# Attention scores and the spread of 1/sum from float16 halves, the rope's row swap moved to DMA, zero fills and late loads spread over the units

## What was changed

Queries and keys are kept as two float16 halves: GpSimd makes cosine product and sum in place, ScalarE rounds the sum to the high half, GpSimd subtracts for the low half. The scores are three float16 products (high-high, high-low, low-high) in place of one in float32. The swap of neighbouring rows is two SBUF-to-SBUF DMAs per tensor and unit in place of VectorE's shuffle, and VectorE does the sine for all units. 1/sum is made by VectorE as before; GpSimd scales it and makes two halves, and TensorE spreads them by twice as many float16 products. For step 0 of a unit ScalarE copies both turned tiles in one instruction, and VectorE none. The loads of x for the last two batch rows, of ten experts' second weights, and the zero fill of the experts' rows are issued among the units.

```diff
--- before.py
+++ after.py
...
         raw = [sb(f"raw{m}", [128, S]) for m in range(2)]
         rot_s = [sb(f"rot_s{m}", [128, S]) for m in range(2)]
-        qk = sb("qk", [128, 2, 2, S])
+        qk = sb("qk", [128, 2, 2, 2, S], f16)
         p_sb = [[sb(f"p_sb{i}{a}", [128, (i + 1) * 128]) for a in range(2)] for i in range(QT)]
-        pt_sb = [sb(f"pt_sb{a}", [128, PT_BLOCKS, 128]) for a in range(2)]
+        pt_all = sb("pt_all", [128, 2, PT_BLOCKS, 128])
+        pt_sb = [pt_all[:, a, :, :] for a in range(2)]
         row_max = [sb(f"row_max{v}", [128, 2 * QT]) for v in range(2)]
         row_sum = [sb(f"row_sum{v}", [128, 2 * QT]) for v in range(2)]
         row_inv = sb("row_inv", [128, 2 * QT])
...
+        def copies_by_dve(steps):
+
+            return steps - (steps + QT - 1) // QT
...
-            for b in range(1, B):
-                load_x(b)
+            load_x(1)
...
-            for e in range(EARLY_EXPERT):
-                sp.dma_start(fw2[:, e, :], w12[e, :, F:2 * F]).then_inc(fw2_ld, 16)
-            sp.wait_ge(zeroed, 1)
-            for g in range(GROUPS):
-                sp.dma_start(xg[g][:, 0:E].bitcast(f16).rearrange("(n p) e -> p n e", p=128),
-                             zero.unsqueeze(1).broadcast_to([128, TILES, 2 * E])).then_inc(cleared, 16)
-                sp.dma_start(xg[g][:, E:ROW // 2], spare).then_inc(cleared, 16)
-            for e in range(1, NX):
+            def clear(g, part):
+
+                if part == 0:
+                    sp.wait_ge(zeroed, 1)
+                    sp.dma_start(xg[g][:, E:ROW // 2], spare).then_inc(cleared, 16)
+                some = range(part * 6, min(part * 6 + 6, TILES))
+                sp.dma_start(xg[g][some.start * 128:some.stop * 128, 0:E].bitcast(f16).rearrange("(n p) e -> p n e", p=128),
+                             zero.unsqueeze(1).broadcast_to([128, len(some), 2 * E])).then_inc(cleared, 16)
+
+            def swap(u, m):
+
+                sp.wait_ge(mid_free, JOB_DONE[("qk"[m], u)])
+                for p in range(2):
+                    sp.dma_start(rot_s[m][p:128:2, :], raw[m][1 - p:128:2, :]).then_inc(swapped[m], 16)
+
+            def next_expert(e):
+
                 sp.wait_ge(fw_hi, e)
...
+            for u in range(UNITS):
+                for m in range(2):
+                    swap(u, m)
+                if u in (2, 3):
+                    load_x(u)
+                if 4 <= u < 4 + EARLY_EXPERT:
+                    sp.dma_start(fw2[:, u - 4, :], w12[u - 4, :, F:2 * F]).then_inc(fw2_ld, 16)
+                if 3 <= u < 19:
+                    clear((u - 3) // 8, (u - 3) % 8)
+                if u % 2 == 1 and u >= 3 and u // 2 < NX:
+                    next_expert(u // 2)
...
                 if kind == "n":
                     pe.wait_ge(o_inv, job[1] + 1)
                     for i in range(QT):
-                        for a in range(2):
-                            last = mm(bank[0][a * 64:a * 64 + 64, i * 128:(i + 1) * 128],
-                                      row_inv[:, 2 * i + a:2 * i + a + 1].broadcast_to([128, DH]),
-                                      ident[:, :], start=True, stop=True)
+                        for part in range(2):
+                            for a in range(2):
+                                last = mm(bank[0][a * 64:a * 64 + 64, i * 128:(i + 1) * 128],
+                                          inv_parts[:, part, 2 * i + a:2 * i + a + 1].broadcast_to([128, DH]),
+                                          ident_h[:, :], start=part == 0, stop=part == 1, skip_group_check=True)
...
             def scores(u, i):
                 g = u * QT + i
                 if i == 0:
-                    pe.wait_ge(rot_sum, u * 2 + 2)
+                    pe.wait_ge(qk_lo_done, u * 2 + 2)
...
-                for a in range(2):
-                    rows = slice(a * 64, a * 64 + 64)
-                    mm(pair[i % 2][:, a, 0:n], qk[rows, u % 2, 0, i * 128:(i + 1) * 128], qk[rows, u % 2, 1, 0:n],
-                       start=True, stop=False, skip_group_check=True)
+                for k, (q_part, k_part) in enumerate(((0, 0), (0, 1), (1, 0))):
+                    for a in range(2):
+                        rows = slice(a * 64, a * 64 + 64)
+                        mm(pair[i % 2][:, a, 0:n], qk[rows, u % 2, 0, q_part, i * 128:(i + 1) * 128],
+                           qk[rows, u % 2, 1, k_part, 0:n], start=k == 0, stop=False, skip_group_check=True)
                 for a in range(2):
                     last = mm(pair[i % 2][:, a, n - 128:n], ident_b[:, :], future_b[:, :], start=False, stop=True, skip_group_check=True)
                 last.then_inc(score_mm, 1)
...
-                    if g:
-                        pe.wait_ge((pt_a, pt_b)[a], g)
+                    if g and (a == 0 or i == 1):
+                        pe.wait_ge(pt_a, g)
+                    elif g:
+                        pe.wait_ge(pt_b, copies_by_dve(g))
...
             def unscale(u, m):
                 n = 2 * u + m
                 if n >= 2:
-                    act.wait_ge(rot_sum, n - 1)
+                    act.wait_ge(qk_lo_done, n - 1)
                 elif n == 0:
                     act.wait_ge(bias_scaled, 1)
                 act.wait_ge(mid_ready, JOB_AT[("qk"[m], u)])
                 A(raw[m][:, :], bank[0][:, :], ACT.Identity, bias=bqk[:, m, u % HP:u % HP + 1],
                   scale=(-SCORE_SCALE / WS, 1.0 / WS)[m]).then_inc(mid_free, 1)
+
+            def qk_round(u, m):
+
+                act.wait_ge(rot_sum, u * 2 + m + 1)
+                if u >= 2:
+                    act.wait_ge(score_mm, (u - 1) * QT)
+                A(qk[:, u % 2, m, 0, :], raw[m][:, :], ACT.Copy).then_inc(qk_hi_done, 1)
...
             first_values(0)
+            qk_round(0, 0)
             first_values(2)
             unscale(1, 0)
+            qk_round(0, 1)
             first_values(4)
+            qk_round(1, 0)
             unscale(1, 1)
             first_values(6)
...
             def evacuate(g):
                 i = g % QT
-                act.wait_ge(pt_mm, g * 2 + 1)
+                act.wait_ge(pt_mm, g * 2 + (2 if i == 0 else 1))
+                if i == 0:
+                    A(pt_all[:, :, 0, :], turned[:, :, 0:128], ACT.Copy).then_inc(pt_a, 1)
+                    return
                 A(pt_sb[0][:, i:4 * i + 1:3, :], bank[2][:, 0:(i + 1) * 128].rearrange("p (j k) -> p j k", k=128), ACT.Copy).then_inc(pt_a, 1)
...
                 if i == 0 and u < UNITS:
                     exps(u, i)
+                if i == 3 and u + 2 < UNITS:
+                    qk_round(u + 2, 0)
+                if i == 1 and u + 1 < UNITS:
+                    qk_round(u + 1, 1)
...
+            def sine(u, m):
+
+                dve.wait_ge(swapped[m], 32 * (u + 1))
+                v.tensor_tensor(rot_s[m][:, :], rot_s[m][:, :], rope[:, 1, :], ALU.mult).then_inc(sin_done, 1)
...
-            rotate(0, 0)
+            sine(0, 0)
             qkv_low(2)
-            rotate(0, 1)
+            sine(0, 1)
             first_values(1)
             first_values(3)
+            v.tensor_scalar(ident_h[:, :], ident[:, :], 1.0 / INV, None, ALU.mult).then_inc(masks_here, 1)
+            sine(1, 0)
             first_values(5)
-            rotate(1, 1)
+            sine(1, 1)
             first_values(7)
...
             def evacuate(g):
                 i = g % QT
+                if i == 0:
+                    return
                 dve.wait_ge(pt_mm, g * 2 + 2)
...
@@ -901,8 +947,8 @@
 
                 dve.wait_ge(exp_done, u * 8 + 8)
                 if u:
-                    dve.wait_ge(mid_ready, JOB_AT[("n", u - 1)])
-                v.reciprocal(row_inv[:, :], row_sum[u % 2][:, :]).then_inc(o_inv, 1)
+                    dve.wait_ge(o_inv, u)
+                v.reciprocal(row_inv[:, :], row_sum[u % 2][:, :]).then_inc(inverted, 1)
...
-                if i % 2 == 1 and u + 2 < UNITS:
-                    rotate(u + 2, i // 2)
...
@@ -1130,6 +1174,8 @@
                     follow(b - 1, hp, i)
                 if b == B - 1 and hp == 0:
                     rows_of_first_group(i)
+                if i % 2 == 1 and u + 2 < UNITS:
+                    sine(u + 2, i // 2)
...
             def rotated(u, m):
 
                 n = 2 * u + m
-                pool.wait_ge(swapped, n + 1)
-                if u not in SIN_ON_DVE:
-                    g.tensor_tensor(rot_s[m][:, :], rot_s[m][:, :], rope[:, 1, :], ALU.mult).then_inc(sin_done, 1)
+                pool.wait_ge(swapped[m], 32 * (u + 1))
                 g.tensor_tensor(raw[m][:, :], raw[m][:, :], rope[:, 0, :], ALU.mult).then_inc(cos_done, 1)
-                if u >= 2:
-                    pool.wait_ge(score_mm, (u - 1) * QT)
                 pool.wait_ge(cos_done, n + 1)
-                if u in SIN_ON_DVE:
-                    pool.wait_ge(sin_dve, 2 * SIN_ON_DVE.index(u) + m + 1)
-                else:
-                    pool.wait_ge(sin_done, 2 * (u - 2) + m + 1)
```

(74 more changed lines are left out.)

## The program it belongs to

```python
def _layernorm(x, axis=-1, eps=1e-05):
    m = jnp.mean(x, axis=axis, keepdims=True)
    v = jnp.var(x, axis=axis, keepdims=True)
    return (x - m) / jnp.sqrt(v + eps)
...
        q = (x @ wq.T + bq).reshape(Bx, Sx, H, DK).transpose(0, 2, 1, 3)
        k = (x @ wk.T + bk).reshape(Bx, Sx, H, DK).transpose(0, 2, 1, 3)
        v = (x @ wv.T + bv).reshape(Bx, Sx, H, DV).transpose(0, 2, 1, 3)
        q, k = _rope(q, k)
        scores = jnp.einsum('bhqd,bhkd->bhqk', q, k)
        causal = jnp.triu(jnp.ones((Sx, Sx), dtype=bool), k=1)
        scores = jnp.where(causal[None, None], -jnp.inf, scores)
        attn = jax.nn.softmax(scores / math.sqrt(DK), axis=-1)
        out = jnp.einsum('bhqk,bhkd->bhqd', attn, v)
        out = out.transpose(0, 2, 1, 3).reshape(Bx, Sx, H * DV)
        return out @ wo.T + bo
...
        diff = x[:, :, None, :] - keys
        dist2 = jnp.sum(diff * diff, axis=-1)
        logits = -dist2 + jnp.einsum('bld,ed->ble', x, rw) + rb
        topv, topi = jax.lax.top_k(logits, TOP_K)
        w = jax.nn.softmax(topv, axis=-1)
        hidden = jax.nn.gelu(jnp.einsum('bld,efd->blef', x, w1) + b1, approximate=False)
        exp_out = jnp.einsum('blef,edf->bled', hidden, w2) + b2
        sel = jnp.take_along_axis(exp_out, topi[..., None], axis=2)
        return jnp.sum(w[..., None] * sel, axis=2)
...
    h = _layernorm(x, axis=-1) * (1 + ca) + sa
    x = x + ga * _L0_attn_ref(h, ...)
    h = _layernorm(x, axis=-1) * (1 + cb) + sb
    x = x + gb * _L0_ffn_ref(h, ...)
    return x
```

## Baseline

| | |
|---|---|
| time, median of 3 runs | 765.2 us (762.0 to 767.5) |
| the profiled execution | 767.6 us, span 765.9 us |
| busy TensorE | 652.0 us (85%) |
| busy VectorE | 520.5 us (68%) |
| busy GpSimd | 431.5 us (56%) |
| busy ScalarE | 395.5 us (52%) |
| mean granted TensorE clock | 0.935 |

### One profiled run, no edit

The page is one execution under the profiler, slowest core; times in us unless marked ns, Lnnn a source line. Parts: engine busy times, 40 slices in busy tenths (PEclk is TensorE's granted clock), DMA queues, the critical chain, the costliest instruction groups (busy, mean ns, idle before and its releaser), DMA issues.

```text
span 765.9 us, 15983 instructions
## 1 busy us (share of the span) xinstructions
PE 652.0 (85%) x5142; PEld 441.1 (58%) x5142; DVE 520.5 (68%) x1543; ACT 395.5 (52%) x1189; POOL 431.5 (56%) x369
## 2 busy tenths in 40 slices
PE   4789999898998898998789889867779999997770
PEld 4345465563574464465345455556668888886660
DVE  5777666767467758457786858627677776776756
ACT  3357657556646646645455554623435555553330
POOL 1757566658545748545447875603447777773340
PEclk9799999999999999999989899999879999999995
DMA  8990000000000000000001101111225433373214
GB/s 263 302 233 2 15 16 12 3 15 15 1 15 1 15 15 2 28 28 2 28 1 39 53 27 47 62 38 27 50 57 106 98 90 93 90 178 84 51 54 140
DMA packets 84615, 45.91 MB, mean 60 GB/s; under 512 B 57668, under 2 KB 75220, under 8 KB 84406
## 3 DMA queue, kind: packets, MB, share of 16 engines
q1 hardware_dynamic: 78454, 33.49, 17.6%
q0 software_dynamic: 6080, 11.41, 4.7%
HBM read 20.08 MB, written 20.16 MB: 53 GB/s over the span
## 4 chain that ended last, share of the span: by engine, by line
PE 61%; DVE 20%; issue 9%; ACT 7%; DVEq 2%; DMA 1%; SPq 0%; POOL 0%; ACTq 0%; POOLq 0%
PE bank L575 10%; PE bank L617 9%; PE pair L546 8%; PE bank L559 7%; PE bank L476 4%; PE bank L504 4%; PE pair L401 4%; PE pair L403 3%; PE pair L402 3%; DVE row_max L892 2%; ACT p_sb L693 2%; PE pair L549 2%; DVE tmp L823 2%; DVE mid L1149 2%; PE bank L401 2%
## 5 line engine op out<-in xcount | busy, mean ns | idle before, releaser
L693 ACT ACTIVATE p_sb<-pair,row_max 128x128 f32<-128x128 f32 (+3 forms) x256 | 132.4, 525 | 69.7 <-DVE row_max L892 68.5
L1240 POOL TENSOR_TENSOR rot_s<-rot_s,rope 128x512 f32<-128x512 f32 x48 | 62.7, 1307 | 120.1 <-DVE rot_s L857 120.1
L1295 POOL DMA_INDIRECT yk<-vo,row_now x94 | 95.4, 1015 | 57.3 <-DVE vo L1140 29.8
L892 DVE TENSOR_REDUCE row_max<-pair 128x2 f32<-128x256 f32 (+3 forms) x128 | 104.5, 816 | 21.3 <-PE pair L549 20.2
L898 DVE COPY pt_sb<-bank 128x128 f32<-128x128 f32 (+3 forms) x128 | 61.7, 482 | 79.2 <-PE bank L559 78.7
L546 PE MATMUL pair<-qk 64*128 64x384 f32 (+3 forms) x512 | 109.9, 507 | 3.6 <-DVE vo L869 3.0
L559 PE MATMUL bank<-ident,p_sb 128*128 128x128 f32 x640 | 98.8, 286 | 14.3 <-ACT pt_sb L699 13.5
L1241 POOL TENSOR_TENSOR raw<-raw,rope 128x512 f32<-128x512 f32 x64 | 88.6, 1385 | 36.4 <-DVE rot_s L857 36.4
L401 PE MATMUL pair<-vo,p_sb 128*128 128x128 f16 x376 | 73.2, 230 | 36.3 <-DVE pt_sb L1174 32.7
L559 PEld LDWEIGHTS bank<-ident,p_sb 128*128 128x128 f32 x640 | 74.6, 145 | 40.0 <-ACT p_sb L693 18.2
L1249 POOL TENSOR_TENSOR qk<-raw,rot_s 128x512 f32<-128x512 f32 x64 | 85.2, 1331 | 20.9 <-PE pair L549 14.6
(11 more groups left out here) (184 smaller groups left out, 1276.3 us busy)
## 6 DMA issues: line engine op xcount, KB each, us to landing
xg<-fw SPq DMA_DIRECT2D x2, 3008.0 KB, 17.4
stage<-in_w SPq DMA_DIRECT2D x16, 256.0 KB, 2.7
fw<-in_w SPq DMA_DIRECT2D x16, 256.0 KB, 4.1
ot<-yk SPq DMA_DIRECT2D x8, 256.0 KB, 2.6
qk<-yk SPq DMA_DIRECT2D x8, 256.0 KB, 5.7
xg<-in_spare SPq DMA_DIRECT2D x2, 752.0 KB, 18.6
vo<-xg SPq DMA_TRANSPOSE x94, 2.5
vo<-xg SPq DMA_DIRECT2D x94, 16.0 KB
```

Source lines behind the costliest of these rows:

```text
L693: A(p_sb[i][a][:, 0:n], pair[i % 2][:, a, 0:n], ACT.Exp, bias=row_max[u % 2][:, k:k + 1], scale=-1.0, accum_out=row_sum[u % 2][:, k:k + 1] ...
L892: v.tensor_reduce(row_max[u % 2][:, 2 * i:2 * i + 2], pair[i % 2][:, :, 0:(i + 1) * 128], axis=AX.X, op=ALU.min).then_inc(maxed, 1)
L1295: g.indirect_dma_start(out=yk[group], out_offset=bass.IndirectOffsetOnAxis(ap=row_now[:, J % YR:J % YR + 1], axis=0), in_=y_sb[J % YR], in ...
```

## On the chip

New time over old: 1.129, so slower.

The changed kernel takes 864.3 us (859.9 to 866.6, 4 runs) where the kernel before takes 765.1 us (4 runs): a ratio of 1.129, 95% interval 1.123 to 1.136. It is slower by 99 us, and the whole of it lies in the attention stage.

The account below looks back on a forecast made before the run. The prediction took a ring through POOL, about 16.8 us per unit against 14.3, to bound the attention stage: thirty units about 75 us, scatters 10 to 15 us, the start a few us; 848 us, range 795 to 890.

Parts of the forecast that it names:

- a ring of waits: Attention stage: once per unit, spread product through ScalarE, TensorE and POOL to the next spread; about 16.8 us with hand-overs.
- TensorE's shorter products: Attention stage: 16-bit score products and 1/sum spread save up to 1 us per unit, but this doesn't reach the end.
- The sum of the ring: One attention unit: about 7.5 us from spread to value product, then links to the next spread; 16.2 us before hand-overs.
- the wrong mean: Attention units of the kernel before: 14.3 us each with all extras, against which 16.8 us was set.
- the forecast's parts: Attention stage: thirty units give about 75 us, POOL's scatters add 10 to 15 us.
- some us for the start: Start of the kernel: loses a few us.
- The scatters inside the ring: Last eight attention units: POOL's scatters, now inside the ring, add 10 to 15 us.
- The swaps by DMA: Attention units: swaps by DMA have some us of slack.
- The strongest way to the other side: POOL's operations are short, ring below 14 us, TensorE's shorter products show, about 750 us; faster by over 1%: 0.12.

## Looking back

### Why the prediction was right

**The main cause.** The forecast was 848 us (795 to 890), by a ring of waits, and 864 us were measured. The change makes TensorE's score products 16-bit, but the rounding that this needs closes that ring through ScalarE, GpSimd and TensorE, passed once per unit. From one spread product to the next (a round) it takes 17.5 us in the first 24 rounds on average, where the same rounds had taken 14.7 us. By the starts of the products in TensorE's timeline, all of this growth lies between the value product and the next spread: 8.8 us on average where it had been 6.0 us. From the spread to the value product the average stayed, 8.6 us before and 8.7 us changed. Behind the value product stands GpSimd's fixed order: the low half of q, cosine and sum of k, and only then the halves of 1/sum, on which TensorE's spread product waits, 98 us in all. With those three small operations moved ahead of q's low half, and nothing else, the kernel took 799 us in place of 864, and the part behind the value product was back at 6.4 us. With the rounding and the low halves left out and float32 scores, all else as changed, it took 743 us. That a ring and not the sum of work sets the time is shown by one more product of about 1.3 us per unit on GpSimd: ahead of the halves of 1/sum it cost 43 us (that part then took 10.1 us), behind q's rotation, where GpSimd waits anyway, 11 us (8.9 us).

**That TensorE's shorter products would not show: right.** The prediction held that the 16-bit products can't reach the end, since the ring is longer than TensorE's work. They did get shorter: at the higher clock a step of 512 columns took 0.82 us in the changed kernel and 1.13 us before. The time rose all the same.

**The sum of the ring: right for a round without extra work, but set against the wrong mean.** From the value product to the next spread the prediction had 8.6 us (value product 2.38, transposes and copy about 0.8, rounding 0.62, q's low half 1.16, cosine and sum 2.76, halves 0.9); a round of the changed kernel at 281 to 299 us took 8.4 us there, 290.36 to 298.78. From the spread to the value product it had 7.5 us, worked out from a round of the kernel before that took 6.2 us. Seven of the first 24 rounds had been that short before (6.2 to 6.4 us), and in the changed kernel they took 7.5 us there on average, as forecast. The other 17 had more work or waits there, 9.6 us on average, and took 9.2 us in the changed kernel. The round at 281 us is one of these: it took 9.2 us (281.14 to 290.36), and the same round had taken 9.8 us before, by the starts of its spread, its value product and the next spread:

```profile
228.22 1.09 PE L476 MATMUL bank<-ident,row_inv 128*64 128x128 f32 x16
...
238.00 2.37 PE L575 MATMUL bank<-pt_sb,vo 128*64 128x512 f32 x16
...
243.24 1.09 PE L476 MATMUL bank<-ident,row_inv 128*64 128x128 f32 x16
```

In the changed kernel TensorE worked there at half the clock (0.50 granted from 281.1 to 284.7 us), and the unscaling was released by k's projection, at 286.65 us, and not by GpSimd's low half, which had ended at 285.89; over the span TensorE released it 17 times and GpSimd 43 times. What the clock alone cost in a round wasn't separated.

So 16.8 us were forecast for a unit; the seven rounds took 16.3 us, the other 17 took 18.0 us, and all 24 took 17.5 us on average. That the growth came out near is partly luck, since a round without extra work was set against a mean of 14.3 us with all extras: the seven rounds grew by 3.8 us (from 12.5), the others by 2.5 us (from 15.5), where 2.5 us had been forecast for each unit. The stage grew by 94 us; the forecast's parts allowed 85 to 90 and some us for the start, which is 850 us and more and not quite the 848 it ended with.

**The scatters inside the ring: about right.** In four of the last units, where two of GpSimd's scatters each fall into the ring, a round took 20.4 us on average, 2.8 us more than the first 24, 11 us in all; 10 to 15 had been forecast. The same four rounds had been 0.7 us above the first 24 in the kernel before too (15.4 and 14.7 us), so about 9 us of it are new.

**The swaps by DMA: right that they don't matter, but for the start.** With the swap put back on VectorE alone the kernel took 869 us in one run. The first score product came 6.2 us later than before in the changed kernel, and 2.5 us later with the swap on VectorE.

**What the prediction didn't see.** There is a second hand-over that can hold the round up. With the halves of 1/sum made ahead of q's low half, ScalarE's unscaling still waits 68 us for GpSimd's low halves, since q or k of the next unit goes into the same tile that the low half is made from. TensorE stands about 41 us in all until the unscaling, where it had been under 4 us before, and the kernel is still 37 us slower than before. How much of this is that hand-over's wasn't shown: the first 24 rounds took 15.1 us there against 14.7 us before, about 11 us together, and the first score product alone came 6 us later. Swapping rows on VectorE there (804 us) doesn't help. Leaving out the rounding and the low halves of q and k, with float32 scores, gave 743 us, 56 us less than that kernel. Whether those 56 us are all waiting, or in part the 40 us of ScalarE's and 76 us of GpSimd's work that go with it, wasn't separated. Nor was it tried to keep the 16-bit scores with a tile of its own for the next unit.

**The strongest way to the other side** had been that GpSimd's short operations keep the ring below 14 us, so that the kernel ends at about 750 us. They were short, 0.2 to 0.25 us each where 0.3 had been estimated, but they are a small part; behind the value product the ring's long links are that product itself (2.38 us) and q's low half, cosine and sum on GpSimd (1.16 to 1.27 us each).

### What to carry to other kernels

Where every engine works in a fixed order, follow one value of the new order round until it comes back to its own engine, and add the rows up: if that ring is longer than the pace of the busiest engine, it sets the time, and shorter work elsewhere can't show. When a change adds a hand-over between engines, place results that another engine is waiting for ahead of those that must wait themselves; here the order of three operations was worth 65 us. Set the ring against the same rounds of the kernel before, with their extra work, and not against a mean over all. And test a supposed ring by putting the same additional work at two places, one inside and one outside.

### What the runs showed of the hardware

TensorE's waits often cost twice, as the engine came out of most of them at its lower clock. These rows of the changed kernel (stretch in us, its length, busy time and instructions of TensorE, of its weight loads PEld, of VectorE, ScalarE and GpSimd, then the granted clock, the DMA share and GB/s) show two stretches behind a wait of 3.46 us ahead of the spread, and one behind a wait of 1.44 us ahead of an earlier spread; the last line is that spread:

```profile
281.10:282.30 1.20, 1.16 (x17) 1.01 (x18) 0.00 (x0) 0.06 (x1) 0.00 (x0) 0.50 0.00 0
282.30:284.70 2.40, 2.40 (x16) 1.64 (x16) 1.60 (x5) 2.35 (x7) 0.00 (x0) 0.50 0.00 0
245.20:246.20 1.00, 0.98 (x20) 0.91 (x21) 0.00 (x0) 0.31 (x1) 0.00 (x0) 1.00 0.00 0
...
245.22 0.64 PE L507 MATMUL bank<-ident_h,inv_parts 128*64 128x128 f16 x16 [1.44 <-POOL inv_parts L1304]
```

The granted clock was 0.50 behind the first wait, that is 1.2 GHz, and 1.00, 2.4 GHz, in the third row. The same 16 spread products took 1.06 us at 281.14 and 0.64 us at 245.22; of the 32 groups of spread products 25 took 1.00 to 1.07 us and five 0.64 us. The mean granted clock from the first score product to the last was 0.95 in the kernel before, 0.84 in the changed kernel, 0.93 with the halves of 1/sum made earlier and 0.98 with float32 scores. The same TensorE instructions of that stage took 421 us in the changed kernel and 388 us with the earlier halves. On the two clock levels, the Trainium skill, "TensorE: Matmul & The Clock Gate", section "What's actually happening", says that an idle array is throttled to half its clock and that activity releases it; the rows agree in both levels and in the direction.
